# Four-layer graph network: edge keys and destination one-hots made in the first sweep and kept in memory, products in place, source indices copied in blocks of 16 tiles

### What does this kernel compute?

```python
    def _L0_gnn_ref(x, edge_index, W, b, gamma, beta):
...
        norm = dinv[src] * dinv[dst]
        h = x @ W
        msg = h[src] * norm[:, None]
        out = jax.ops.segment_sum(msg, dst, num_segments=N) + b
...
        return jax.nn.relu(out)

    def _L1_gnn_ref(x, edge_index, edge_feature, Kv2v, Ke2v, Vv2v, Ve2v, Wu, bu, ln_g, ln_b, Wm, bm, mln_g, mln_b, Wc, bc, bn_g, bn_b):
...
        for h in range(Kv2v.shape[0]):
            K_v = x @ Kv2v[h]
            V_v = x @ Vv2v[h]
            K_E = edge_feature @ Ke2v[h]
            V_E = edge_feature @ Ve2v[h]
            q_i = K_v[dst]
            alpha = jnp.concatenate([q_i * K_v[src], q_i * K_E], axis=1) * scale
            gate = jax.nn.sigmoid(_ln(alpha, ln_g[h], ln_b[h]))
            m = jnp.concatenate([V_v[src], V_E], axis=1)
            m = (m @ Wu[h] + bu[h]) * gate
            m = _leaky(_ln(m @ Wm[h] + bm[h], mln_g[h], mln_b[h]))
            heads.append(jax.ops.segment_sum(m, dst, num_segments=n))
        hv = jnp.concatenate(heads, axis=1)
        out = hv @ Wc + bc
...
        return _leaky(out) + x

    def _L2_gnn_ref(x, edge_index, W, b):
...
        x_j = x[src]
        msg = jax.nn.relu(jnp.einsum('ed,df->ef', x_j, W) + b)
        out = jax.ops.segment_sum(msg, dst, num_segments=n_nodes)
        return out

    def _L3_gnn_ref(feat, beta, src, dst):
...
        e = beta[0] * jnp.sum(nh[src] * nh[dst], axis=-1)
...
        msg = feat[src] * p[:, None]
        out = jax.ops.segment_sum(msg, dst, num_segments=N)
        return out
    edge_index = jnp.stack([src, dst])
    x = _layernorm(x + _L0_gnn_ref(x, edge_index, ...), axis=-1)
    x = _layernorm(x + _L1_gnn_ref(x, edge_index, edge_attr_64, ...), axis=-1)
    x = _layernorm(x + _L2_gnn_ref(x, edge_index, ...), axis=-1)
    x = _layernorm(x + _L3_gnn_ref(x, L3_gnn_beta, src, dst), axis=-1)
    return x
```

### What does the change do?

The first sweep also loads the edge features, makes the edge keys on TensorE, takes them out of PSUM with ScalarE and stores them in `kept_keys`; the one-hots that VectorE makes for this sweep are stored in `kept_hot`. The edge network loads both again and makes neither. Its gathered keys and the loaded edge keys lie side by side in `pair` (four buffers in place of two of `xk`), VectorE multiplies both by `q` in one instruction in place, and ScalarE writes the normalised products to `normal`. The two halves of a group's sums go to banks 1 and 7. In all four sweeps GpSimd copies the source indices of 16 tiles at a time, half a block ahead. `xn` shares its space with buffers of the edge network and is loaded again from `table1` after it.

```diff
--- before.py
+++ after.py
...
+PAIR = D + 2 * H * D
...
+        kept_hot = dram("kept_hot", (NG, P, G * WIN))
+        kept_keys = dram("kept_keys", (NG, P, G * H * D))
         kept_rows = dram("kept_rows", (NG, P, G * ROW3))
...
-        idx_src = [sb(f"idx_src{s}", [P, G], I32) for s in range(U)]
+        idx_src = [sb(f"idx_src{s}", [P, G], I32) for s in range(2)]
         idx_dst = [sb(f"idx_dst{s}", [P, G], I32) for s in range(2)]
+        idx_blk = [sb(f"idx_blk{r}", [P, U * G], I32) for r in range(2)]
...
+        edge0 = [view(G * P, [G, P], (D, P)) for _ in range(2)]
+        keys0 = [view(G * H * D, [G * H * D]) for _ in range(2)]
...
-        xk = [view(G * ROW1, [G, ROW1]) for _ in range(2)]
-        q = [view(G * H * D, [G, H, D]) for _ in range(2)]
+        pair = [view(G * PAIR, [G, PAIR]) for _ in range(U)]
+        normal = [view(G * P, [G, P]) for _ in range(2)]
+        q = [view(G * H * D, [G, H * D]) for _ in range(2)]
         xt = [view(G * P, [G, P]) for _ in range(U)]
-        alpha = [view(G * H * P, [G, H, 2, D]) for _ in range(2)]
...
+                    if p is p0:
+                        after(dve, hot_kept[s % 2], 16 * (2 * k + s // 2))
                     one_hot(onehot[s % 2], g).then_inc(p.hot, 1)
...
-                def edge_half(j):
-                    dve.wait_ge(ke_done, 2 * i + j + 1)
-                    V.tensor_tensor(alpha[z][:, 2 * j:2 * j + 2, :, 1, :],
-                                    psum[:, 1, :].rearrange("p (t h d) -> p t h d", t=2, h=H),
-                                    q[z][:, 2 * j:2 * j + 2, :, :], ALU.mult).then_inc(alpha_e, 1)
-                    dve.wait_ge(alpha_v, i + 1)
-                    dve.wait_ge(alpha_e, 2 * i + j + 1)
-                    for n in range(2 * j * H, 2 * (j + 1) * H):
-                        V.bn_stats(st[:, n, :], alpha[z][:, n // H, n % H, :, :].rearrange("p a d -> p (a d)")
+                def halves(p):
+                    return p.rearrange("p t (a n) -> p t a n", a=2)
+                def stats(t):
+                    for h in range(H):
+                        V.bn_stats(st[:, t * H + h, :], halves(pair[s][:, :, D:PAIR])[:, t, :, h * D:(h + 1) * D]
                                    ).then_inc(stats1, 1)
                 def gate_m(h):
@@ -540,29 +556,31 @@
                     if now[4]:
                         dve.wait_ge(sums1, 2 * (i - 4) + t // 2 + 1)
                         add_tile(added1, i - 4, t, acc[:, :, bass.ds(regs[t], WIN)],
-                                 psum[:, 7, (t % 2) * 2 * WIN:(t % 2 + 1) * 2 * WIN].rearrange(
+                                 psum[:, 1 + 6 * (t // 2), (t % 2) * 2 * WIN:(t % 2 + 1) * 2 * WIN].rearrange(
                                      "p (j w) -> p j w", j=2))
                 if now[0]:
-                    after(dve, alpha_t, H * (i - 1))
-                    dve.wait_ge(kv_in[z], landed)
-                    dve.wait_ge(q_in[z], landed)
-                    V.tensor_tensor(alpha[z][:, :, :, 0, :],
-                                    xk[z][:, :, D:ROW1].rearrange("p t (h d) -> p t h d", h=H),
-                                    q[z], ALU.mult).then_inc(alpha_v, 1)
+                    dve.wait_ge(kv_in[s], 64 * (k + 1))
+                    dve.wait_ge(keys_in[s], 16 * (k + 1))
+                    dve.wait_ge(q_in[z], 64 * (2 * k + s // 2 + 1))
+                    V.tensor_tensor(halves(pair[s][:, :, D:PAIR]), halves(pair[s][:, :, D:PAIR]),
+                                    q[z].unsqueeze(2).to_broadcast([P, G, 2, H * D]), ALU.mult).then_inc(products, 1)
                     after(dve, chain1, i * CH)
-                    edge_half(0)
+                    dve.wait_ge(products, i + 1)
+                    stats(0)
+                    stats(1)
                 if now[1]:
                     after(dve, o_done, 2 * (i - 2))
                     gate_m(0)
+                if now[0]:
+                    stats(2)
+                    stats(3)
+                if now[1]:
+                    gate_m(1)
...
-                    after(dve, sums1, 2 * (i - 4))
-                    one_hot(onehot[odd], i - 3).then_inc(chain2, 1)
                     V.tensor_tensor(y[odd], o_sb[odd], root[:, Q:2 * Q].unsqueeze(2).to_broadcast([P, Q, D]),
                                     ALU.mult).then_inc(chain2, 1)
...
+            act.wait_ge(t0_out, 16)
+            def keys_out(g, k, s, inside):
+                z = s % 2
+                after(act, keys_kept[z], 16 * (2 * k + s // 2))
+                for j in range(2):
+                    act.wait_ge(keys0_done, 2 * g + j + 1)
+                    A.activation(keys0[z][:, 2 * j * H * D:2 * (j + 1) * H * D], psum[:, 2 + 2 * z + j, :],
+                                 ACT.Copy).then_inc(keys0_out, 1)
+            steps(act, keys_out, NG, U)
...
-                def norm(g, z, h):
+                def norm(g, slot, z, h):
+                    after(act, alpha_t, H * g + h - 1)
                     for t in range(G):
-                        at_ = alpha[z][:, t, h, :, :].rearrange("p a d -> p (a d)")
+                        at_ = pair[slot][:, t, D:PAIR].rearrange("p (a n) -> p a n", a=2)[:, :, h * D:(h + 1) * D]
+                        to = normal[h % 2][:, t, :].rearrange("p (a d) -> p a d", a=2)
                         n = t * H + h
-                        A.activation(at_, at_, ACT.Identity, bias=shift[z][:, n:n + 1],
+                        A.activation(to, at_, ACT.Identity, bias=shift[z][:, n:n + 1],
                                      scale=rstd[z][:, n:n + 1]).then_inc(normed, 1)
...
                     last.then_inc(p.sums, 1)
+                    if p is p0:
+                        keys(g, k, s, z)
+                def keys(g, k, s, z):
+                    pe.wait_ge(edge0_in[z], 16 * (2 * k + s // 2 + 1))
+                    for j in range(2):
+                        after(pe, keys0_out, 2 * (g - 2) + j + 1)
+                        for t in range(2):
+                            last = M.matmul(psum[:, 2 + 2 * z + j, t * H * D:(t + 1) * H * D],
+                                            edge0[z][:, 2 * j + t, :], ke[D:P, :], start=True, stop=True)
+                        last.then_inc(keys0_done, 1)
...
-                def edge_k(j):
-                    pe.wait_ge(ea_in[s], 16 * (k + 1))
-                    after(pe, alpha_e, 2 * i + j)
-                    for t in range(2):
-                        last = M.matmul(psum[:, 1, t * H * D:(t + 1) * H * D], xt[s][D:P, 2 * j + t, :], ke[D:P, :],
-                                        start=True, stop=True)
-                    last.then_inc(ke_done, 1)
...
                 def sums(j):
-                    pe.wait_ge(chain2, C2 * (i - 4) + 1)
+                    pe.wait_ge(hot_in[z], 16 * (2 * (k - 1) + s // 2 + 1))
                     pe.wait_ge(msg_ready, i - 3)
-                    after(pe, added1, G * (i - 4) + 2 * j)
+                    after(pe, added1, G * (i - 5) + 2 * j + 2)
                     for t in (2 * j, 2 * j + 1):
                         for half in range(2):
                             at_ = (t % 2 * 2 + half) * WIN
-                            last = M.matmul(psum[:, 7, at_:at_ + WIN],
+                            last = M.matmul(psum[:, 1 + 6 * j, at_:at_ + WIN],
                                             msg[z][:, t * H + 2 * half:t * H + 2 * half + 2, :].rearrange("p h d -> p (h d)"),
                                             onehot[z][:, t, :], start=True, stop=True)
                     last.then_inc(sums1, 1)
...
+            def next_block(blk, r, landed, copied):
+                for s in range(U):
+                    after(pool, landed[s], 64 * (blk - 1))
+                K.tensor_copy(idx_blk[r][:, :], src_t[:, bass.ds(blk * U * G, U * G)]).then_inc(copied, 1)
+            def blocks(body, landed, copied, first=1):
+                def pair_of(kk, inside):
+                    for r in range(2):
+                        blk = 2 * kk + r
+                        pool.wait_ge(copied, blk + 1)
+                        for s in range(U):
+                            if s == U // 2 and (inside or blk + 1 < NBK):
+                                next_block(blk + 1, (r + 1) % 2, landed, copied)
+                            body(blk * U + s, s, idx_blk[r][:, s * G:(s + 1) * G])
+                        if not inside and blk + 1 == NBK:
+                            break
+                next_block(0, 0, landed, copied)
+                for kk in range(first):
+                    pair_of(kk, False)
+                with pool.Fori(first, NBK // 2) as kk:
+                    pair_of(kk, True)
+                pair_of(NBK // 2, False)
             def plain(p, table):
-                def body(g, k, s, inside):
-                    after(pool, p.rows_in[s], 64 * k)
-                    K.tensor_copy(idx_src[s][:, :], src_t[:, bass.ds(g * G, G)]).then_inc(p.idx, 1)
-                    pool.wait_ge(p.idx, g + 1)
```

(147 more changed lines are left out.)

38 lines of the change are left out of this document (16 added, 22 removed).

### What did one profiled run look like?

How to read it: one execution, slowest core, us unless ns; L and a number is a source line. 1 busy time by engine, 2 the same in 40 slices (tenths; PEclk the granted TensorE clock), 3 DMA queues, 4 the chain that set the end, 5 groups by cost and what they waited for, 6 DMA issues and landing times.

```text
span 17801.3 us, 231614 instructions
## 1 busy us (share of the span) xinstructions
PE 11205.7 (63%) x52461; PEld 8279.5 (47%) x52462; DVE 10797.0 (61%) x29437; ACT 5021.6 (28%) x10532; POOL 10715.0 (60%) x10914
## 2 busy tenths in 40 slices
PE   5333335888888888888888888733333355555565
PEld 4222223666666565656566656522222233333454
DVE  7222225888888888888888888732222333333776
ACT  0000002555555555555555555400000011111000
POOL 0666664666666666666666666556666566666000
PEclk9999998888888888888888888755555555555555
DMA  0000002222222222222222222100000111111111
GB/s 25 22 22 22 22 22 70 62 63 64 61 62 63 64 62 62 62 62 62 62 62 62 62 63 64 42 22 22 22 22 22 29 46 46 46 46 46 51 48 40
DMA packets 474914, 838.02 MB, mean 47 GB/s; under 512 B 151155, under 2 KB 264980, under 8 KB 472725
## 3 DMA queue, kind: packets, MB, share of 16 engines
q0 software_dynamic: 310272, 637.61, 13.3%
q1 hardware_dynamic: 164116, 195.98, 3.6%
HBM read 755.78 MB, written 77.21 MB: 47 GB/s over the span
## 4 chain that ended last, share of the span: by engine, by line
DVE 30%; issue 27%; POOL 24%; PE 13%; DVEq 4%; POOLq 1%; ACT 1%; DMA 0%; SPq 0%; ACTq 0%
POOL arena L1096 22%; DVE acc L406 5%; DVE arena L529 4%; PE psum L977 4%; DVE arena L618 2%; DVE arena L588 2%; PE psum L939 2%; DVE arena L523 2%; PE psum L954 2%; DVE arena L561 2%; PE psum L947 2%; DVEq L329 1%; POOL idx_src L1103 1%; DVE arena L607 1%; DVE arena L603 1%
## 5 line engine op out<-in xcount | busy, mean ns | idle before, releaser
L1096 POOL DMA_INDIRECT arena<-table,idx_src x6464 | 6216.8, 962 | 4461.7 <-DVE arena L523 1803.1
L406 DVE TENSOR_TENSOR acc<-acc,psum 64x128 f32 (+2 forms) x6464 | 2041.1, 316 | 4230.0 <-PE psum L904 3019.2
L904 PE MATMUL psum<-arena 128*64 128x128 f32 x6464 | 1585.9, 427 | 3274.3 <-DMA arena<-table,idx_src 3274.3
L904 PEld LDWEIGHTS psum<-arena 128*64 128x64 f32 x6464 | 1266.1, 223 | 3593.9 <-issue 3569.1
L781 ACT ACTIVATE arena<-arena 128x128 f32<-128x128 f32 x6464 | 2648.8, 483 | 620.2 <-DVE arena L609 620.2
L1096 POOL DMA_INDIRECT arena<-table1q,idx_dst x1616 | 1873.1, 1159 | 492.3 <-issue 492.3
L787 ACT ACTIVATE arena<-psum,cols 128x512 f32<-128x512 f32 x1616 | 1256.1, 777 | 3047.8 <-PE psum L947 3044.6
L964 PEld LDWEIGHTS psum<-wm,arena 128*128 128x128 f32 x12928 | 1742.0, 202 | 560.2 <-issue 464.4
L954 PE MATMUL psum<-arena,wvu 128*128 128x512 f32 x3232 | 1966.9, 695 | 1.4 <-DVE arena L535 1.4
L964 PE MATMUL psum<-wm,arena 128*128 128x64 f32 x12928 | 1797.5, 285 | 0.1
L761 ACT ACTIVATE small<-small 128x49 f32<-128x49 f32 (+1 forms) x7 | 1.6, 233 | 6252.5 <-DVE small L365 3716.9
(11 more groups left out here) (171 smaller groups left out, 14815.5 us busy)
## 6 DMA issues: line engine op xcount, KB each, us to landing
arena<-table,idx_src POOLq DMA_INDIRECT x6464, 2.4
kept_rows<-arena SPq DMA_DIRECT2D x404, 132.0 KB, 1.7
arena<-kept_rows SPq DMA_DIRECT2D x404, 132.0 KB, 2.1
arena<-in_edge_t SPq DMA_DIRECT2D x404, 128.0 KB, 2.8
arena<-table1q,idx_dst POOLq DMA_INDIRECT x1616
table<-arena SPq DMA_DIRECT2D x7, 1120.0 KB, 4.2
table1q<-arena SPq DMA_DIRECT2D x7, 896.0 KB, 6.4
table<-arena SPq DMA_DIRECT2D x2, 1568.0 KB, 5.1
```

The costliest lines, as they stand in the source:

```text
L406: V.tensor_tensor(at_, at_, sums, ALU.add).then_inc(added, 1)
L904: last = M.matmul(psum[0:D, z, t * WIN:(t + 1) * WIN], rows[s][:, t, :], onehot[z][:, t, :], start=True, stop=True)
L1096: K.indirect_dma_start(out=dst[:, t, :], out_offset=None, in_=table, in_offset=bass.IndirectOffsetOnAxis(ap=idx[:, t:t + 1], axis=0)).then ...
```

### How long did it take before?

| what | value |
|---|---|
| time, median of 3 runs | 17780.12 us (17768.55 to 17810.48) |
| profiled execution: time, span | 17803.45 us, 17801.3 us |
| busy, share of the span | PE 63%, DVE 61%, ACT 28%, POOL 60% |
| mean DMA rate over the span | 47 GB/s |

### What happened to the run time?

The edit saved 6.6% of the run time.

The changed kernel takes 16,614.5 us (median; 16,609.8 to 16,620.0), against 17,788.5 us for the kernel before in the same rounds: a ratio of 0.9341, 95% interval 0.9326 to 0.9355. The change is faster by 1,174 us. The forecast was 15,550 us (15,000 to 16,350), so the direction was right and the gain little more than half of the one forecast.

The account below looks back on a forecast made before the run. It took GpSimd to bound the plain-gather sweeps, TensorE the changed first sweep and VectorE the edge network; savings of 430 + 360 + 250 + 1,200 = 2,240 us gave 15,550 us, between 15,000 and 16,350.

Parts of the forecast that it names:

- take turns there: Edge network: VectorE bounds a group near 18.2 us in place of 21.2, 3 us x 404 = 1,200 us saved.
- The step that failed in this stage: Edge network: VectorE's products, 1.57 + 2 x 0.68 us before, become one estimated at 2.6 us.
- The fourth sweep: 360 us were forecast: Fourth sweep, bound by GpSimd at 5.85 us a group: one index copy for four groups saves some 360 us.
- The third sweep: 430 us were forecast: Third sweep, bound by GpSimd: a group needs about 4.9 us, 1.1 us x 404 groups = 430 us saved.
- the wait for the copy: Sweeps of plain gathers: one index copy for four groups takes away GpSimd's wait of 0.85 us a group.
- The first sweep: 250 us were forecast: First sweep: with four key matmuls added a group, TensorE bounds it near 5.4 us a group, 250 us saved.
- the term that was mis-sized is the key matmuls: First sweep: four key matmuls cost TensorE 3.4 us a group, at twice 427 ns each, beside 2.0 us busy.
- The traffic was hidden: Edge network: 768 KB a group stored and reloaded are hidden, with DMA engines busy a fifth of this stage.
- The way to a slower kernel that was named: Edge network: clock falling from 0.83 to 0.50 adds 1,480 us, making the time 18,200 us; slower had chance 0.05.

### Why was the prediction right in direction and gave nearly twice the gain?

The kernel became 1,174 us faster (17,788.5 to 16,614.5 us, ratio 0.9341) where 2,240 us were forecast. Every stage that was said to gain did, and each by less: of the 1,057 us that are missing in the profiled spans, 499 are the edge network's, 328 the fourth sweep's, 123 the third's and 105 the first's.

**The main cause of the gain: VectorE, which bounds the edge network, waits less there; this stage gave 701 us of 1,183 in the profiled spans.** The forecast had VectorE and TensorE take turns there, the key matmuls, the one-hots and the waits of the two engines for each other's sums go, and a group fall from 21.2 to 18.2 us. It fell to 19.4 us. VectorE's idle time fell from 3.7 to 1.5 us a group, near the 1.7 us that the forecast left (18.2 - 16.5). Its work did not fall, as forecast, but rose from 17.5 to 17.9 us. What single edits gave is known in part. With TensorE's key matmuls put back (beside one bank for the sums) the kernel took 275 us more than with one bank alone, 0.68 us a group. A single bank for the sums cost 519 us where GpSimd's addition was left out, and nothing where it was there. No run put back the one-hots (0.68 us of VectorE's work a group) or the smaller set of buffers, so their shares are not shown.

**The step that failed in this stage was the size of VectorE's products.** They were put at 2.6 us, between numbers of the kernel before, as if VectorE ran alone. They measured 3.85 us in the mean. Alone they take 2.28 us, less than the estimate; the rest is a wait inside the instruction for GpSimd, which at that moment adds `mb`, the shift of a layer norm, to another group's messages. In the timeline GpSimd's addition began 0.15 us ahead of the products, and they ended 2.15 us after it ended. The products' 1.25 us above the estimate are the 1.2 us by which a group missed its forecast; VectorE carried 17.9 us a group and not 16.5. With the addition left out the products took 2.29 us, a group 17.5 us and the kernel 15,853.9 us (ratio 0.8935), against a forecast of 18.2 us a group. So the rest of the account of this stage holds, and the addition costs its whole shortfall and somewhat more, 1.8 us a group, 1.56 us of it in the products. TensorE's granted clock rose from 0.79 to 0.88 in that kernel too, but VectorE had waited only 0.3 us a group for TensorE before, so the clock can explain little of it.

It was in the profile of before. The gathered half of the products had a mean of 1,568 ns and a longest of 3,422 ns, another VectorE instruction on the same 1,024 elements took 1,218 ns, and GpSimd's addition had a mean of 2,966 ns where its multiplication took 2,362 ns (3000 to 12500 us):

```profile
L1121 POOL TENSOR_TENSOR arena<-arena,mb 128x1024 f32<-128x1024 f32 x404 | 1198.4, 2966 | 31.7
L1118 POOL TENSOR_TENSOR arena<-arena,mg 128x1024 f32<-128x1024 f32 x404 | 954.2, 2362 | 60.7 <-DVE arena L618 53.9
```

Either engine waited for the other there. In this group of the kernel before it was GpSimd: its addition, 2.34 us at the shortest, takes 3.44 us beside products that start at the same moment.

```profile
6022.51 1.23 DVE L550 TENSOR_TENSOR arena<-arena 128x1024 f32<-128x1024 f32 x1 [0.31 <-issue]
```

```profile
6022.51 3.44 POOL L1121 TENSOR_TENSOR arena<-arena,mb 128x1024 f32<-128x1024 f32 x1
```

In another group VectorE waited: its products began 0.13 us behind the addition and took 3.30 us, 1.22 us at the shortest.

```profile
3252.14 3.30 DVE L550 TENSOR_TENSOR arena<-arena 128x1024 f32<-128x1024 f32 x1 [0.24 <-issue]
```

```profile
3252.01 2.35 POOL L1121 TENSOR_TENSOR arena<-arena,mb 128x1024 f32<-128x1024 f32 x1
```

The forecast read the 1,568 ns as the work itself. The Trainium skill, in "SBUF — State Buffer", section "Who interferes with whom", states that a VectorE instruction with both inputs in SBUF contends with a GpSimd instruction that reads SBUF, that the port pair which the two share is an exclusive lock, and that the order of issue decides who blocks. The traces agree with it: 3.85 us with the collision, 2.30 us without.

**Moving the collision is not removing it.** With the addition put behind the next gathers the products fell to 2.30 us, but the leaky ReLU then waited 1.47 us a group for the addition, and the kernel took 16,573 us, 0.25% less. The 1.3 us a group expected from this did not come, because the addition's result has a user close behind. In the same way the second bank for the sums looked worth nothing (16,575 us with one bank, 16,614 us with two): it saved VectorE 1.1 us of waiting a group, and the products, started earlier, ran 1.1 us longer into the addition. Only without the addition did it show its 1.28 us.

**The fourth sweep: 360 us were forecast, 31.5 us came.** The step said that GpSimd bounds it and that a shorter index copy comes through in full. GpSimd's work did shrink, but a ring of waits of nearly the same length was there already: the gathers of group x wait for the scores of group x-4, VectorE forms these behind the dot products of group x-3, and TensorE does those behind the turn of group x-2, for which that group's gathers have to land. In the timeline one turn of the ring is 4.09 us (first to last gather of a group) + 2.60 us (landing) + 0.28 + 0.96 us (turn) + 2.19 us (dot products) + 0.75 us (VectorE to the score) + 0.79 us (to the gather), 11.66 us for two groups, 5.8 us each. Before, a group took 5.85 us. With the dot products done ahead of the turn a group took 5.02 us, and the sweep 309 us less. That the sweep was close to a second bound was not looked at.

**The third sweep: 430 us were forecast, 307 us came.** GpSimd bounds it, as said. The term was mis-sized by 0.3 us a group: the wait for the copy (0.85 us) was counted as gone, but a gather with nothing to wait for still starts 1.25 us after the one before it, 0.95 us of work and 0.30 us of issue, so four of them take 5.0 us. A group measured 5.2 us against the forecast 4.9. (1.1 us times 404 groups is 444 us, not the 430 that went into the sum.)

**The first sweep: 250 us were forecast, 145 us came.** TensorE bounds it, as forecast. The step missed by 0.2 us a group, 5.6 us against 5.4, and the term that was mis-sized is the key matmuls: put at 3.4 us a group, twice the time of the sums' matmuls, they kept TensorE busy 3.8 us, and with the 2.0 us of the sums, some of it overlapping, they left it no idle time at all. In the edge network the same four matmuls take 3.1 us; why they take longer here, no run shows.

**The traffic was hidden, as forecast.** DMA engines were busy 36% of the edge network's stretch in place of 21%, and no wait for the reloaded keys or one-hots shows there. In the first sweep the DMA engines were busy 60% of the time, and VectorE waited 2.2 us a group until the one-hots were stored; TensorE, which bounds that sweep, did not wait. The way to a slower kernel that was named, a granted clock of 0.50 in the edge network, did not come: it was 0.79, against 0.83 before.

### What carries over to other kernels?

Before a duration from a profile goes into a sum, compare its mean with its shortest and with other instructions of the same size; where the mean is over a quarter higher (1,568 against 1,215 ns here), look in the timeline for what the other engine does at that moment, and ask whether the change brings the two together. A wait saved on the bounding engine shifts everything behind it, so check which instruction of VectorE with two inputs in the state buffer will then start beside a GpSimd instruction. For a stage bounded by one engine, add up the longest ring of waits through its buffers as well: it was 5.8 us where the engine needed 5.0.

### What did the runs show of the hardware?

- VectorE's product of two operands in the state buffer, 128x2048 float32, takes 2.28 us alone and 4.35 us beside a GpSimd addition that started 0.15 us ahead (4.45 us at the longest); the profile counts the wait as busy time.
- GpSimd's copy of four indices a partition took 2.25 us (0.18 us alone) where it came up beside those products, and ended with them.
- An indirect gather is held up too. Beside the products, with the addition moved away, one took 3.04 us and ended 0.88 us after them, against 0.95 us alone:

```profile
6013.95 2.29 DVE L566 TENSOR_TENSOR arena<-arena 128x2048 f32<-128x2048 f32 x1 [0.17 <-issue]
...
6014.08 3.04 POOL L1126 DMA_INDIRECT arena<-table,idx_blk  x1
```

- The leaky ReLU, a VectorE instruction of another kind with two operands in the state buffer, does the same to gathers. With the addition left out a gather that started beside it took 1.57 us and ended 0.84 us after it:

```profile
6009.78 1.22 DVE L583 SCALAR_TENSOR_TENSOR arena<-arena 128x1024 f32<-128x1024 f32 x1
```

```profile
6010.27 1.57 POOL L1126 DMA_INDIRECT arena<-table1q,idx_dst  x1 [0.30 <-issue]
```
